# Two-layer FFN with LoRA on Trainium2: tables split early on GpSimd, TensorE blocks moved, and a first weight chunk in two column ranges

### What does this kernel compute?

```python
# layer 0: cond
c0 = x @ W0.T + b0 + 0.5 * (x @ A0[label0]) @ B0.T
# layer 0: top-1 of 8 experts, the logit is the weight
l0 = c0 @ route_w.T;  v, i = top_k(l0, 1)
x1 = x + sum_e onehot(i)[e] * v * (c0 @ A_e.T) @ Bw_e.T
# layer 1: cond
c1 = x1 @ W1 + (x1 @ A1[label1]) @ B1[label1]
# layer 1: top-2 of 8 experts, renormalised softmax, plus a base map
p = top_k(softmax(c1 @ W_router.T), 2), divided by its sum
out = x1 + c1 @ W_base.T + b_base + 2 * sum_e p[e] * (c1 @ A_stack_e.T) @ B_stack_e.T
```

### What does the change do?

- SP loads chunk 0 of `cat1_w1` as two column ranges, 392 to 904 first, then 0 to 392. ACT and DVE split each range by itself, and PE multiplies chunk 0 by block n = 1 for c = 0 and 1, then by block n = 0. The counts of the semaphores follow.
- POOL places A1 for both elements of the first pair right after `place_a0`, then makes both parts of both expert tables (`exp_b1` scaled in place first). ACT's two copies and DVE's operation for these go.
- DVE takes `route0(0, 1)` before `sum_m1(0, *)`.
- PE takes two chunks of `side1(0, 0)` ahead of `multiply_w1(3, *)`, not three; the other two follow `score0(1, 0)`. In pair 0, `base1(0, 1, early)` moves from behind `adapt_side1` to before the turns of `gated0`. In the last pair, chunk 2 of `side1(3, 1)` moves ahead of `adapt_side1(3, 0)`.

```diff
+    FIRST_COLS = [((NB, NFIRST), (0, NB))] + [((0, NFIRST),)] * (KC - 1)
+    FIRST_SPLITS = [len(FIRST_COLS[0]) + k for k in range(KC)]
@@ SP
             def load_cat1_w1(k):
-                sp.dma_start(cat1_w1_n[:, k, 0:NFIRST], cat1_w1[:, k, 0:NFIRST]).then_inc(cat1_w1_in[k], 16)
+                for n, (a, b) in enumerate(FIRST_COLS[k]):
+                    sp.dma_start(cat1_w1_n[:, k, a:b], cat1_w1[:, k, a:b]).then_inc(cat1_w1_in[k][n], 16)
@@ POOL
             place_a0(0, 0)
             place_a0(1, 1)
+            pool.wait_ge(lora1_gathered, 16 * B)
+            place_a1(0, 0)
+            place_a1(1, 1)
+            pool.wait_ge(exp_b_in, 16)
+            exp_b0 = [e[:, :, :].rearrange("p c n -> p (c n)") for e in exp_b0_s]
+            pool.tensor_copy(exp_b0[HIGH], exp_b_n[:, 0, :]).then_inc(exp_b0_high, 1)
             pool.wait_ge(exp_b0_high, 1)
-            low(exp_b0_s[LOW][:, :, :].rearrange("p c n -> p (c n)"), exp_b_n[:, 0, :],
-                exp_b0_s[HIGH][:, :, :].rearrange("p c n -> p (c n)")).then_inc(exp_b0_low, 1)
+            low(exp_b0[LOW], exp_b_n[:, 0, :], exp_b0[HIGH]).then_inc(exp_b0_low, 1)
+            pool.tensor_scalar(exp_b1_n, exp_b_n[:, 1, :], SCALE_FFN1, None, ALU.mult).then_inc(exp_b1_scaled, 1)
+            pool.wait_ge(exp_b1_scaled, 1)
+            pool.tensor_copy(exp_b1_s[HIGH][:, :], exp_b1_n).then_inc(exp_b1_high, 1)
+            pool.wait_ge(exp_b1_high, 1)
+            low(exp_b1_s[LOW][:, :], exp_b1_n, exp_b1_s[HIGH][:, :]).then_inc(exp_b1_low, 1)
             for c in range(FIRST):
                 low_m1(c, 0)
                 low_m1(c, 1)
             low_m1(2, 0)
-            pool.wait_ge(lora1_gathered, 16 * B)
-            place_a1(0, 0)
-            place_a1(1, 1)
             low_m1(2, 1)
@@ PE
             def multiply_first_w1(k):
-                pe.wait_ge(cat1_w1_low, k + 1)
+                if k == 0:
+                    for n in (1, 0):
+                        pe.wait_ge(cat1_w1_low, 2 - n)
+                        for c in range(FIRST):
+                            multiply_w1(c, n, range(1))
+                    return
+                pe.wait_ge(cat1_w1_low, FIRST_SPLITS[k])
...
-            side1(0, 0, range(KC - 1))
+            side1(0, 0, range(KC // 2))
...
-                side1(p, 0, range(KC) if p > 0 else range(KC - 1, KC))
+                side1(p, 0, range(KC) if p > 0 else late)
...
                 turn_u1(p, 1)
+                if p == 0:
+                    base1(p, 1, early)
                 turn_gated0(q, 0)
...
                 if q < PAIRS - 1:
-                    base1(p, 1, early)
+                    if p > 0:
+                        base1(p, 1, early)
                     ffn0(q)
...
-            side1(p, 1, range(1, KC // 2))
+            side1(p, 1, range(1, KC - 1))
             adapt_side1(p, 0)
-            side1(p, 1, late)
+            side1(p, 1, range(KC - 1, KC))
@@ ACT
             def high_first(k):
-                act.wait_ge(cat1_w1_in[k], 16)
-                copy(cat1_w1_s[HIGH][:, k, 0:NFIRST], cat1_w1_n[:, k, 0:NFIRST]).then_inc(cat1_w1_high, 1)
+                for n, (a, b) in enumerate(FIRST_COLS[k]):
+                    act.wait_ge(cat1_w1_in[k][n], 16)
+                    copy(cat1_w1_s[HIGH][:, k, a:b], cat1_w1_n[:, k, a:b]).then_inc(cat1_w1_high, 1)
...
-            act.wait_ge(exp_b_in, 16)
-            copy(exp_b0_s[HIGH][:, :, :].rearrange("p c n -> p (c n)"), exp_b_n[:, 0, :]).then_inc(exp_b0_high, 1)
...
-            copy(exp_b1_s[HIGH][:, :], exp_b_n[:, 1, :], scale=SCALE_FFN1).then_inc(exp_b1_high, 1)
@@ DVE
-            low_w1(0, 0, 0, NFIRST)
+            for n, (a, b) in enumerate(FIRST_COLS[0]):
+                low_w1(n, 0, a, b)
...
             route0(0, 0)
+            route0(0, 1)
             sum_m1(0, 0)
             sum_m1(0, 1)
-            route0(0, 1)
...
-            dve.wait_ge(exp_b1_high, 1)
-            dve.scalar_tensor_tensor(out=exp_b1_s[LOW][:, :], in0=exp_b_n[:, 1, :], scalar=SCALE_FFN1,
-                                     in1=exp_b1_s[HIGH][:, :].bitcast(F32), op0=ALU.mult, op1=ALU.subtract
-                                     ).then_inc(exp_b1_low, 1)
```

More of the change, by code:

```diff
@@ L120, in adaln_ffn_kernel @@
         y = sb("y", [P, 3, D])
+        exp_b1_n = exp_b_n[:, 1, :]
         b_base_n, b_base_s = y[0:1, 2, :], y[0:1, 0:2, :].bitcast(F32R)
@@ L158, in adaln_ffn_kernel @@
         w0_cat0_in = [sem(f"w0_cat0_in_{k}") for k in range(KC)]
-        cat1_w1_in = [sem(f"cat1_w1_in_{k}") for k in range(KC)]
+        cat1_w1_in = [[sem(f"cat1_w1_in_{k}_{n}") for n in range(len(FIRST_COLS[k]))] for k in range(KC)]
         a0_gathered = [sem(f"a0_gathered_{p}") for p in range(PAIRS)]
@@ L162, in adaln_ffn_kernel @@
             sem(n) for n in ("w0_turned", "warm_filled", "zero_filled", "stack_zeroed"))
+        exp_b1_scaled = sem("exp_b1_scaled")
         b_base_split, last_y_ready = sem("b_base_split"), sem("last_y_ready")
@@ L556, in _ @@
             multiply_lora_b1(1)
-            pe.wait_ge(cat1_w1_low, KC + 1)
+            pe.wait_ge(cat1_w1_low, FIRST_SPLITS[-1] + 1)
             multiply_w1(2, 0, range(KC // 2))
@@ L914, in _ @@
             for k in range(1, KC):
-                low_w1(k, k, 0, NFIRST)
+                low_w1(FIRST_SPLITS[k] - 1, k, 0, NFIRST)
             low_u0(0, 0)
             low_u0(0, 1)
-            low_w1(KC, slice(0, KC), NFIRST, NW)
+            low_w1(FIRST_SPLITS[-1], slice(0, KC), NFIRST, NW)
             dve.wait_ge(lora_b1_high, 1)
```

### What did one profiled run look like?

One profiled execution on the slowest core, in us unless ns is written; L12 is line 12 of the kernel. 1 busy time (PEld: TensorE's weight loads), 2 busy tenths in 40 slices (PEclk: granted clock), 3 DMA queues, 4 the chain that ended last, 5 costly groups with the idle time before them and its releaser, 6 DMA issues.

```text
span 95.4 us, 1684 instructions
## 1 busy us (share of the span) xinstructions
PE 86.3 (91%) x582; PEld 82.1 (86%) x582; DVE 54.9 (58%) x171; ACT 38.3 (40%) x104; POOL 19.1 (20%) x48
## 2 busy tenths in 40 slices
PE   5999669999899199999699999999999999989980
PEld 5899659998889199999499999999999999979960
DVE  4862079399597502116938826838826849644730
ACT  4902196544827301424335235154235155232440
POOL 7205000000793970721200020300020200000000
PEclk9999999999999999999999999999999999999999
DMA  2979998953209999400000831102001202000205
GB/s 42 355 260 357 407 388 249 266 203 85 81 10 161 107 119 108 148 7 0 3 3 0 216 121 59 51 0 110 0 0 40 76 0 110 0 0 0 110 26 194
DMA packets 6475, 10.66 MB, mean 112 GB/s; under 512 B 691, under 2 KB 3507, under 8 KB 6468
## 3 DMA queue, kind: packets, MB, share of 16 engines
q1 hardware_dynamic: 6466, 10.57, 40.4%
q10 hardware_dynamic: 2, 0.00, 0.0%
HBM read 7.44 MB, written 2.10 MB: 100 GB/s over the span
## 4 chain that ended last, share of the span: by engine, by line
PE 66%; DVE 13%; DMA 6%; SPq 4%; ACT 4%; issue 3%; DVEq 0%
PE acc L371 40%; PE layer L371 7%; PE layer L441 7%; DMA cat_w_n<-in_cat_w_dram 6%; PE bank_x_u L371 3%; DVE cat_w_s L804 2%; PE layer L363 2%; ACT cat_w_s L648 2%; DVE m_f L829 2%; SPq L221 2%; PE acc L508 2%; PE bank_gated L371 1%; DVE gated L845 1%; SPq L228 1%; DVE top_at L841 1%
## 5 line engine op out<-in xcount | busy, mean ns | idle before, releaser
L371 PE MATMUL acc<-m_b,x_t 128*128 128x408 f32 x84 | 17.9, 356 | 2.0 <-issue 2.0
L371 PEld LDWEIGHTS acc<-m_b,x_t 128*128 128x128 f32 x84 | 15.0, 188 | 2.4 <-issue 2.4
L371 PE MATMUL acc<-cat_w_s 128*128 128x392 f32 (+1 forms) x96 | 15.4, 312 | 0.8 <-DVE cat_w_s L804 0.8
L371 PEld LDWEIGHTS acc<-cat_w_s 128*128 128x128 f32 x96 | 14.5, 188 | 1.1 <-DVE cat_w_s L804 1.1
L371 PE MATMUL acc<-m_a,x_t 128*128 128x256 f32 x84 | 12.2, 285 | 0.0
L371 PEld LDWEIGHTS acc<-m_a,x_t 128*128 128x128 f32 x84 | 11.1, 189 | 0.1
L441 PE MATMUL layer<-m,x_t 128*128 128x168 f32 x64 | 10.3, 307 | 0.7 <-issue 0.7
L441 PEld LDWEIGHTS layer<-m,x_t 128*128 128x128 f32 x64 | 9.3, 190 | 1.0 <-issue 0.9
L319 POOL CAST m_b<-lora_g 128x64 fp32r<-128x64 f32 x8 | 2.4, 298 | 31.0 <-PE acc L371 30.8
L648 ACT ACTIVATE x_t<-x_f 128x512 fp32r<-128x512 f32 x8 | 5.1, 632 | 6.7 <-DVE x_f L857 6.3
L804 DVE TENSOR_TENSOR cat_w_s<-cat_w_n,cat_w_s 128x904 fp32r<-128x904 f32 (+1 forms) x5 | 5.4, 1123 | 3.5 <-ACT cat_w_s L648 3.5
(11 more groups left out here) (107 smaller groups left out, 148.4 us busy)
## 6 DMA issues: line engine op xcount, KB each, us to landing
x_t<-in_x_turned_dram SPq DMA_DIRECT2D x4, 512.0 KB, 5.2
cat_w_n<-in_cat_w_dram SPq DMA_DIRECT2D x4, 452.0 KB, 7.1
out_dram<-y SPq DMA_DIRECT2D x7, 256.0 KB, 2.0
w_cat_n<-in_w_cat_dram SPq DMA_DIRECT2D x4, 340.5 KB, 3.9
g_stack<-g SPq DMA_DIRECT2D x3, 324.0 KB
lora_a_g<-in_lora_a_dram SPq DMA_DIRECT2D x8, 64.0 KB, 2.1
cat_w_n<-in_cat_w_dram SPq DMA_DIRECT2D x1, 512.0 KB, 8.0
lora_g<-in_lora_dram SPq DMA_DIRECT2D x8, 64.0 KB, 2.8
```

The lines of the kernel that those rows point to most:

```text
L371: last = pe.matmul(dst, left[a], right[b], start=start and n == 0, stop=stop and n == 2, skip_group_check=True)
```

### How long did it take before?

| | |
|---|---|
| median of 3 runs | 98.15 us (97.85 to 98.75) |
| profiled execution, time | 97.66 us |
| its span | 95.4 us |
| PE busy | 86.3 us, 91% |
| DVE busy | 54.9 us, 58% |
| ACT busy | 38.3 us, 40% |
| POOL busy | 19.1 us, 20% |
| DMA | 10.66 MB, mean 112 GB/s |

### Faster or slower?

The kernel now needs 4.4% less time.

| | before | after |
|---|---|---|
| median | 98.75 us (96.91 to 99.65, 10 runs) | 93.23 us (92.73 to 94.03, 10 runs) |
| ratio | | 0.956, 95% interval 0.951 to 0.962 |
| span of the profiled execution | 95.4 us | 92.1 us |
| same, of the second profile of after (run e1) | | 91.4 us |
| PE / POOL busy, first profile | 86.3 / 19.1 us | 86.5 / 23.5 us |

A forecast was written before the change was run, and what follows sets the result against it. PE, busy 91% of a 95.4 us span, bounds the kernel, so only its waits can go. Gains 0.2 + 0 + 0 + 2.04 + 0.72 + 0.45 = 3.4 us; forecast 94.5 us, 8 in 10 runs within 93.6 to 95.7.

The forecast's parts named there:

- Term 4: `place_a1` early on POOL: PE's wait before `side1(0, 0)` goes, gain 2.04 us, bounds 1.6 and 2.1.
- Term 6: Last pair: three more products ahead of `adapt_side1(3, 0)` fill PE's wait for `u1`, gain 0.45 us, bounds 0.3 and 0.55.
- Term 1: Start: split load of chunk 0 removes a 0.8 us wait, but a later `lora1` gather leaves a gain of 0.2 us.
- the 21.6: Sign at the start: the prediction is wrong if `multiply_lora_b1(0)` starts later than 21.6 us.
- Term 2: DVE order, `route0(0, 1)` ahead of `sum_m1(0, *)`: the same steps end at the same moment, 0 us, bounds +0.1 and -0.1.
- Term 3: Expert tables on POOL: five operations, conversions and scaling taken at 0.7 us each, hidden; ACT and DVE gain nothing; 0 us.
- the 24.5 to 26.5: Sign for the tables on POOL: `low_m1(0, 0)` on POOL begins at 24.5 to 26.5 us.
- the link that the forecast feared: DVE's low part of `lora_b1`, before `multiply_lora_b1(0)`, might stand behind a `place_a1` operation through locked ports, costing 0.32 us.
- rival (b): Link to `lora_b1` later, by port lock or longer stall: start gives -0.1 to -0.5, total 94.8 to 95.2 us; chance 0.15.
- `g_stack`: Sign on PE: the prediction is wrong if a wait for `g_stack` appears; its copies were expected in 0.8 us early.
- Term 5: Pair 0: `base1(0, 1, early)` moved into PE's gate wait, gain 0.72 us, bounds 0.4 and 0.75.

The follow-up runs named there:

- e1: The changed kernel run again unaltered, as reference beside the kernel before: 93.48 us, ratio 0.958 to before.
- e2: The changed kernel with chunk 0 of `cat1_w1` loaded, split and multiplied whole, as before: 93.77 us, ratio 0.960 to before.
- e5: The changed kernel with the expert tables split over ACT, POOL and DVE again, `place_a1` still early: 94.26 us, ratio 0.968 to before.
- e11: The changed kernel with DVE's `sum_m1(0, 0)` and `(0, 1)` ahead of its low part of `lora_b1`: 92.79 us, ratio 0.951 to before.
- e10: The changed kernel with the three POOL operations for `exp_b1` moved behind `low_m1(3, 1)`: 93.32 us, ratio 0.955 to before.
- e7: The changed kernel with DVE's `route0(0, 1)` back behind `sum_m1(0, 0)` and `(0, 1)`: 93.71 us, ratio 0.961 to before.
- e6: The changed kernel with `base1(0, 1, early)` back behind `adapt_side1`: 94.16 us, ratio 0.966 to before.
- e8: The changed kernel with chunk 2 of `side1(3, 1)` back behind `adapt_side1(3, 0)`: 94.16 us, ratio 0.965 to before.
- e12: e11 plus the first half of `multiply_w1(2, 0)` moved on PE to before `multiply_lora_b1(0)`: 92.87 us, ratio 0.950 to before.
- e3: The kernel before with only the first pair's `place_a1` ahead of POOL's expert table and `side1(0, 0)` in two halves: 95.39 us, ratio 0.975 to before.
- e9: The changed kernel with both the expert tables and DVE's route order put back: 93.70 us, ratio 0.958 to before.
- e4: The changed kernel with the loads of `exp_b` and `x(1)` issued behind the six later A0 gathers: 97.37 us, ratio 0.999 to before.

### Why the forecast held, and where its steps did not

**Direction and most of the size.** The forecast said that the time comes from PE's waits, the largest from POOL's queue; the stages show it. Its sum was 3.4 us, the second profile has 4.0. What the forecast lacks lies in terms 4 and 6. That the sum came so near is in part luck, as term 1 shows.

**Term 1: right size (0.2; measured 0.22), wrong cause, and so luck.** The step "the last gather lands 0.47 us later, because SP issues one DMA more" failed. SP's fourth `cat1_w1` issue took 0.83 us in the first profile, not 1.45, and the last gather was issued at 15.41, no later than the 15.49 of before; but it landed 3.9 us after, not 2.9. e2 has the same landing without the extra load. That the landing bounds the start after the change was right: ACT stands idle for it, and in e2 and e1 1.5 us of earlier PE work became 0.06. Before the change it did not: the gather was in at 18.4, and ACT, at the rest of W1 until then (17.99 us, 1.06 long), took it up at 18.94. How much is left of the 0.8 us thus hangs on the landing. In the executions of after, e1 and e5 to e11, which are alike up to there but for small moves on DVE, `multiply_lora_b1(0)` began between 20.52 (e10, landing at 18.2) and 21.67 (first profile, landing at 19.35), a gain of 0.85 us or a loss of 0.3. The first profile even passes the 21.6 that the forecast named as a sign of being wrong; the reason was the landing, neither SP's issues nor the ports. Why landings differ from run to run is not settled.

**Term 2: 0 as forecast, with a step that is wrong.** The description of the kernel before and the forecast both have it that `multiply_lora_b1(1)` shares a bank with block c = 0, n = 1 of `m1`. It does not, and so does not wait for `sum_m1(0, 1)`: bank 3 is that of `m0`'s last chunk, block c = 0, n = 1 of `m1` is in bank 5. PE went on after 2.37 us, not 2.91. The half microsecond came back as the new 0.5 us wait before `ffn0(0)`, whose chain over ACT and DVE has kept its length, and that part of the argument held (e7).

**Term 3: hidden, as forecast; two prices off.** The scaling took 1.50 us, not 0.7, and the first conversion 1.36 us where it began beside DVE's low part of `lora_b1`; `low_m1(0, 0)` began at 26.37, inside the 24.5 to 26.5 given (27.15 in the first profile, outside). "ACT's copies didn't stand on the path" held for the old order only: in the new one the copy of `exp_b0` would cost 0.44 us (e5).

**The shared ports.** The forecast had seen only POOL stretched. After, DVE is held too (timelines of the first profile of after, then of e6: POOL, DVE and PE):

```profile
27.15 1.02 POOL L330 TENSOR_TENSOR m_b<-m_f,m_b 128x392 fp32r<-128x392 f32 x1
...
27.39 1.32 DVE L823 TENSOR_TENSOR y<-y 1x512 fp32r<-1x512 f32 x1
...
30.59 2.41 DVE L823 TENSOR_TENSOR x_t<-x_f,x_t 128x512 fp32r<-128x512 f32 x2
```

```profile
30.05 0.73 POOL L330 TENSOR_TENSOR m_a<-m_f,m_a 128x256 fp32r<-128x256 f32 x1
30.75 1.47 POOL L330 TENSOR_TENSOR m_b<-m_f,m_b 128x392 fp32r<-128x392 f32 x1
...
30.03 2.74 DVE L820 TENSOR_TENSOR x_t<-x_f,x_t 128x512 fp32r<-128x512 f32 x2
...
31.39 1.03 PE L383 MATMUL acc<-m_b,x_t 128*128 128x408 f32 x4 [0.20 <-DVE x_t L820]
```

The operation on `y`, the low part of `b_base`, took 0.76 us before; here it began while POOL was in `low_m1(0, 0)`. The pair for `x_t`, `low_x1`, took 1.28 before. The Trainium skill (SBUF — State Buffer, Who interferes with whom) has the pair of ports locked by whichever starts first; these rows agree, in both directions. On the link that the forecast feared, DVE's low part of `lora_b1`, DVE was first and POOL paid (1.36 us for a conversion in e1, 0.61 alone). The lock of rival (b) did not come about there. It did for `low_x1`: in the eight profiled executions with POOL's full list (after, e1, e2, e6, e7, e8, e11, e12) the pair took 1.30 to 2.74 us, over 1.8 in six of them, and in the five with less on it ahead of `low_m1` (before, e3, e5, e9, e10) 1.28 each time. PE lost by it only where the pair was longest or late: from `side1(0, 0)` to the next product it took 1.11 to 1.13 us in most, 1.22 in e12, 1.24 in the first profile and 1.60 in e6. So POOL's longer list cost 0.5 us in one execution, about 0.1 in two and nothing in the other five, a price that the forecast did not have.

**Term 4: mechanism right, size off.** 2.04 forecast, 2.20 + 0.27 measured. The wait of 2.04 counts from the modelled end of the last product, though the next can start about 0.15 us before that end (in e1 `side1(0, 0)` starts at 30.71, the product ahead of it ends at 30.87); and the wait for `low_m1(3, 0)`, above, was read as nothing. `g_stack` is in no list of PE's waits.

**Term 5: right.** 0.72 forecast, 0.67 between the second turn of `gated0` and `adapt_side1(3, 0)`.

**Term 6: mechanism right, size off.** 0.45 forecast, 0.61 measured. The idle time of the weight loads, 0.7, was the better measure than the 0.5 made of it and PE's 0.35.

**What stays open.** The stages account for 4.0 us between one execution of each kernel, the ratios of the result and of e1 for 4.3 and 4.1; the difference is within their intervals. The medians over all executions differ by 5.5 and, in e1, by 4.6 us; what more there is in them goes with the granted clock, and is told in the last section. Why the gather lands when it does, and with it how much of term 1 a given execution keeps, is not explained.

### What carries over to other kernels?

A long wait of PE whose last releaser is a small operation deep in another engine's list is the cheapest gain: ask what that operation itself needs, and queue it there. When an early stage is sped up, look for the transfer that the stage after next waits for: here a gather turned 1.5 us of earlier products into 0.06 (e2), and of the two tries to put work into that wait one brought `ffn0(0)` 0.6 us nearer (e11) and the other added nothing (e12). A list made longer on an engine off the path is not free for certain either: look how often it then overlaps with an engine that shares its ports, in more than one execution. Two edits that cost and pay for each other can be told apart only by undoing each alone and both.

### What did the runs show of the hardware that was not expected?

A GpSimd `tensor_scalar` of 128 x 512 fp32 took 1.49 to 1.50 us where a conversion of the same shape took 0.61 (1.93 where it overlapped DVE's work, in e4). DVE's two subtractions from SBUF, 1.28 us alone, took up to 2.74 beside POOL's. The last of eight equal gathers landed 2.8 to 4.0 us after its issue; in most executions the one before took 2.2 to 2.7.

The granted clock goes with PE's long waits. Of the 39 executions of the kernel before that ran beside the experiments, 17 had a mean granted clock of 0.976 to 0.983 and took 98.5 to 100.2 us; the other 22, at 0.994 or more, took 96.9 to 98.8. In e4 it was 6 of 12. In the 78 executions of the other kernels (after, e1 to e3, e5 to e12) the mean was never under 0.993. Before and e4 are the two in which PE, once at work, stands idle for over 2 us in one go (2.04 and 2.56 us; 1.4 at most in the profiles of the others), and in e4's trace the fall to 1.2 GHz follows that wait. e3, which takes away little more than this wait, had no such fall in 6 executions. So early `place_a1` most likely also frees the kernel from these falls, a gain that the 4.4% mostly leaves out; it is not shown, as no execution of before with the low clock has a trace.
